# Attention over user histories on one core: negative maxima as the bias of the exponential, one mask in four built by VectorE, and a reordered start and tile end

## The edit

VectorE widens the maxima with a factor of -1 and transposes them to `minus_max` in SBUF; ScalarE takes the exponentials of the two chunks in two instructions with that as bias, whose second result is the sum, so that VectorE's subtraction and its reduction of the exponentials are gone. The mask matrices of groups 4, 8, ... 44 are built by VectorE in one instruction (`expand_marks`) instead of marks on VectorE and an expansion on GpSimd. GpSimd's fetches of gate values move by a step. At the end of a tile TensorE projects the values after the attention sums of its step instead of ahead of them, and what follows on VectorE and ScalarE comes a step later. At the start the counts and scales are made ahead of the copies of the weights, and ScalarE takes three of the seven copies of the turned logs. The diff, cut to its core:

```diff
+
+
+def by_vector(group):
+    return group % 4 == 0 and 4 <= group < 48
+
+
+def vector_masks(end):
+    return sum(by_vector(group) for group in range(end))
...
             def step(i):
                 if i.inside(0, GROUPS):
                     multiply(i, 0)
-                if i.inside(0, 4 - FIRST_TILES):
-                    fetch_gate_values(i + FIRST_TILES)
-                if i.const % GROUPS_PER_TILE == 2 and i.per(GROUPS_PER_TILE).inside(0, TILES - 4):
-                    fetch_gate_values(i.per(GROUPS_PER_TILE) + 4)
+                if i.inside(1, 5 - FIRST_TILES):
+                    fetch_gate_values(i - 1 + FIRST_TILES)
+                if i.const % GROUPS_PER_TILE == 2 and i.inside(4, GROUPS) and (i.per(GROUPS_PER_TILE) + 3).inside(0, TILES):
+                    fetch_gate_values(i.per(GROUPS_PER_TILE) + 3)
                 if i.const % GROUPS_PER_TILE == 3 and i.inside(0, GROUPS):
                     fetch_windows((i - 3).per(GROUPS_PER_TILE))
-                if (i + 2).inside(0, GROUPS):
+                if (i + 2).inside(0, GROUPS) and not by_vector(i.const + 2):
                     build_mask_weights(i + 2)
                 if i.inside(0, GROUPS):
                     multiply(i, 1)
...
+            def copy_turned_logs(n):
+
+                first, end = TURNS[n]
+                act.wait_ge(logs_turned, n + 1)
+                nc.scalar.activation(
+                    logs_p[:, :, first:end].rearrange("p m j -> p j m"),
+                    attn_ps[n % 2][:, 0:P * (end - first)].rearrange("p (j m) -> p j m", m=ALL_CHUNKS), ACT.Copy)\
+                    .then_inc(logs_copied_a, 1)
+
...
                     ins.then_inc(scored_a, 1)
 
             def exponentials(g):
-                act.wait_ge(shifted, g.times(1, 1))
-
-                if g.due(1):
-                    act.wait_ge(exp_sums_ready, g.times(1))
+                act.wait_ge(gmax_spread, g.times(1, 1))
+
                 if g.due(1):
                     act.wait_ge(attn_w_ready, g.times(1))
-                nc.scalar.activation(exps[:, :, :], raw[g.const % 2][:, :, :], ACT.Exp).then_inc(exps_ready, 1)
+                if g.due(1, -1):
+                    act.wait_ge(attn_sums_ready, g.times(1, -1))
+                for c in range(CHUNKS):
+                    ins = nc.scalar.activation(exps[:, c, :], raw[g.const % 2][:, c, :], ACT.Exp,
+                                               bias=minus_max[:, g.const % 2, c:c + 1],
+                                               accum_out=exp_sums[:, g.const % 2, c:c + 1])
+                ins.then_inc(exps_ready, 1)
 
...
                 if behind:
                     sum_products(i - 1, 1, 3, 10)
-                if place == 0 and (i - 8).inside(0, GROUPS):
-                    inverse_deviation(Step(k - 2))
                 if place == 3 and (i - 7).inside(0, GROUPS):
                     copy_attended_t(Step(k - 1))
...
                     exponentials(i - 1)
                 if place == 0 and (i - 8).inside(0, GROUPS):
+                    inverse_deviation(Step(k - 2))
+                if place == 1 and (i - 9).inside(0, GROUPS):
                     store(Step(k - 2))
...
@@ -569,7 +591,15 @@
             copy_sums(Step(0))
             copy_mean(Step(0))
             copy_query(Step(0))
-            run_steps(step, 0, GROUPS + 4)
+            copy_turned_logs(1)
+            sum_products(Step(0), 0, 0, 4)
+            copy_turned_logs(3)
+            sum_products(Step(0), 0, 4, SP_[0])
+            copy_sums(Step(1))
+            copy_mean(Step(1))
+            copy_query(Step(1))
+            copy_turned_logs(5)
+            run_steps(step, 1, GROUPS + 5)
             act.wait_ge(stored, 16 * TILES)
 
 
...
                 pe.wait_ge(consts_built, 17)
-                pe.wait_ge(weights_loaded, 16 * 3)
-                pe.matmul(max_ps[:, 0:D], wq_sb, wk_sb, start=True, stop=True).then_inc(weights_ps, 1)
-                pe.transpose(turn_ps[:, 0:D], wv_sb, ident[:, :]).then_inc(weights_ps, 1)
-                pe.wait_ge(weights_ready, 2)
                 pe.wait_ge(scale_chain, 4)
                 pe.matmul(scales_ps, spread_scale, group_of, start=True, stop=True).then_inc(scales_spread, 1)
                 pe.matmul(cnt_ps, spread_cnt, tile_of, start=True, stop=True).then_inc(scales_spread, 1)
+                pe.wait_ge(weights_loaded, 16 * 3)
+                pe.matmul(sums_ps[:, 0:D], wq_sb, wk_sb, start=True, stop=True).then_inc(weights_ps, 1)
+                pe.transpose(turn_ps[:, 0:D], wv_sb, ident[:, :]).then_inc(weights_ps, 1)
...
 
                 if n == 0:
-                    pe.wait_ge(mask_w_ready, g.times(1, 1))
+                    if by_vector(g.const):
+                        pe.wait_ge(vector_mask_ready, vector_masks(g.const + 1))
+                    else:
+                        pe.wait_ge(mask_w_ready, g.times(1, 1) - vector_masks(g.const + 1))
                     if g.due(1):
                         pe.wait_ge(sums_copied, g.times(1))
+                    else:
+                        pe.wait_ge(weights_ready, 2)
                 pe.wait_ge(x_loaded[g.const % X_SLOTS][n], g.per(X_SLOTS).times(16, 16))
...
                     masked_sums(i + 1, 1)
-                if i.const % GROUPS_PER_TILE == 3 and (i - 7).inside(0, GROUPS):
-                    project_values((i - 7).per(GROUPS_PER_TILE))
                 if attend:
                     attention_sums(g, 0, 8)
...
                     turn_attended(i - 3)
+                if i.const % GROUPS_PER_TILE == 3 and (i - 7).inside(0, GROUPS):
+                    project_values((i - 7).per(GROUPS_PER_TILE))
 
             prepare()
             masked_sums(Step(0), 0)
             masked_sums(Step(0), 1)
             turn_sums(Step(0))
             queries(Step(0))
-            turn_logs(0)
-            turn_logs(1)
-            run_steps(step, 0, GROUPS + 4)
+            for n in range(4):
+                turn_logs(n)
+            run_steps(step, 0, GROUPS + 5)
 
 
         @block.vector
...
-                        .then_inc(marks_ready, 1)
+                    dve.wait_ge(mask_w_ready, g.times(1, -1) - vector_masks(g.const - 1))
+                values, bound, _ = row_marks(g)
+                nc.vector.tensor_tensor(marks[g.const % 2][:, :, :], values,
+                                        bound.rearrange("p (c j) -> p c j", c=1).to_broadcast([P, CHUNKS, J]),
+                                        ALU.is_gt).then_inc(marks_ready, 1)
+
+            def expand_marks(g):
+
+                dve.wait_ge(sums_ready, g.times(1, -1))
+                values, _, bound = row_marks(g)
+                size = CHUNKS * J
+                nc.vector.scalar_tensor_tensor(
+                    out=mask_w[g.const % 2][:, :, :, :].rearrange("p c j b -> p (c j) b"),
+                    in0=values.rearrange("p c (j b) -> p (c j) b", b=1).to_broadcast([P, size, USERS_PER_CHUNK]),
+                    scalar=bound, in1=own_ps.rearrange("p (j b) -> p j b", j=1).to_broadcast([P, size, USERS_PER_CHUNK]),
+                    op0=ALU.is_gt, op1=ALU.mult).then_inc(vector_mask_ready, 1)
 
             def score(g, c, j):
...
             def widen_maxes(g):
                 dve.wait_ge(gmax_ready, g.times(1, 1))
-                nc.vector.tensor_copy(gmax_wide[:, :].rearrange("p (b t) -> p b t", t=BLOCKS),
-                                      gmax.rearrange("p (b t) -> p b t", t=1)
-                                      .to_broadcast([P, SQUARE // BLOCKS, BLOCKS])).then_inc(gmax_widened, 1)
+                nc.vector.tensor_scalar(gmax_wide.rearrange("p (b t) -> p b t", t=BLOCKS),
+                                        gmax.rearrange("p (b t) -> p b t", t=1)
+                                        .to_broadcast([P, SQUARE // BLOCKS, BLOCKS]), -1.0, None, ALU.mult)\
+                    .then_inc(gmax_widened, 1)
 
             def spread_maxes(g):
                 dve.wait_ge(gmax_widened, g.times(1, 1))
-                nc.vector.transpose(gmax_p, gmax_wide[:, :]).then_inc(gmax_spread, 1)
-
-            def shift(g):
-                dve.wait_ge(gmax_spread, g.times(1, 1))
-                nc.vector.tensor_tensor(raw[g.const % 2][:, :, :], raw[g.const % 2][:, :, :],
-                                        gmax_p[:, 0:CHUNKS].rearrange("p (c j) -> p c j", j=1)
-                                        .to_broadcast([P, CHUNKS, J]), ALU.subtract).then_inc(shifted, 1)
...
                     ALU.mult).then_inc(attn_w_ready, 1)
 
-                if g.due(1):
-                    dve.wait_ge(attn_sums_ready, g.times(1))
-                nc.vector.tensor_reduce(exp_sums[:, :], exps[:, :, :], AX_X, ALU.add).then_inc(exp_sums_ready, 1)
-
             def invert_denominators(k):
                 dve.wait_ge(attn_sums_ready, k.times(GROUPS_PER_TILE, GROUPS_PER_TILE))
...
             def copy_weights():
                 dve.wait_ge(weights_ps, 2)
```

(99 more changed lines are left out.)

7 lines of the change are left out of this document (1 added, 6 removed).

## What the kernel has to compute

```python
decay = exp(-alpha * age) * mask
mean_hist = (items * mask).sum(1) / (mask.sum(1) + 1e-6)
q = mean_hist @ Wq.T                                # k = items @ Wk.T, v = items @ Wv.T
scores = (q . k) * scale + log(decay + 1e-12)       # masked entries: -inf
attn = softmax(scores); long_term = attn . v
short_term = mean of the (up to) 5 items that end at the mask count
g = sigmoid([mean popularity, mean age of the same 5] @ gate_w.T + gate_b)
user = g * short_term + (1 - g) * long_term
out = layernorm(user) * gamma + beta
```

## Baseline

| what | value |
|---|---|
| timed runs | 648.25 us median (647.82 to 648.77) |
| the profiled execution | 649.1 us, its span 647.2 us, granted TensorE clock 0.952 |
| VectorE (DVE) busy | 576.6 us, 89% |
| GpSimd (POOL) busy | 558.2 us, 86% |
| TensorE (PE) busy | 544.6 us, 84% |
| ScalarE (ACT) busy | 525.6 us, 81% |
| data moved | 220.08 MB, mean 340 GB/s |
| chain that ended last | PE 31%, POOL 24%, ACT 23%, DVE 10%, issue 9%, DMA 2% |

### Profiler output for the unedited kernel

One profiled execution on the slowest core, in us unless ns is written; L12 is line 12 of the kernel. 1 busy time (PEld: TensorE's weight loads), 2 busy tenths in 40 slices (PEclk: granted clock), 3 DMA queues, 4 the chain that ended last, 5 costly groups with the idle time before them and its releaser, 6 DMA issues.

```text
span 647.2 us, 24956 instructions
## 1 busy us (share of the span) xinstructions
PE 544.6 (84%) x7744; PEld 360.8 (56%) x7744; DVE 576.6 (89%) x4694; ACT 525.6 (81%) x3161; POOL 558.2 (86%) x262
## 2 busy tenths in 40 slices
PE   0658998989889897997989899898988988999875
PEld 0434665646556565664656466564655646666643
DVE  2799898998969899896999979899798999999995
ACT  3166897979879697987979779796989988999993
POOL 5499998998978899898999979899799989999980
PEclk9998798989979899997999989798999999999989
DMA  8999798998979899897999979799799999999500
GB/s 291 412 407 355 307 404 314 392 388 321 398 272 397 308 398 387 300 401 274 403 355 390 399 260 398 269 415 383 302 399 350 397 397 341 393 384 405 201 23 8
DMA packets 42035, 220.08 MB, mean 340 GB/s; under 512 B 5168, under 2 KB 7856, under 8 KB 41776
## 3 DMA queue, kind: packets, MB, share of 16 engines
q1 hardware_dynamic: 36144, 211.80, 83.4%
q0 software_dynamic: 2304, 5.33, 2.2%
q10 hardware_dynamic: 3456, 1.38, 0.8%
HBM read 217.44 MB, written 1.05 MB: 338 GB/s over the span
## 4 chain that ended last, share of the span: by engine, by line
PE 31%; POOL 24%; ACT 23%; DVE 10%; issue 9%; DMA 2%; ACTq 0%; POOLq 0%; DVEq 0%
ACT products L467 18%; POOL products L366 14%; PE attn_ps L598 14%; PE sums_ps L598 5%; DVE unused_v L789 5%; POOL mask_w L376 5%; PE query_ps L634 4%; PE turn_ps L623 4%; POOL pop_win L391 3%; POOL age_win L391 2%; PE turn_ps L686 2%; DMA products<-in_L_rec_Wv_dram 2%; ACT attended L486 1%; DVE attn_w L848 1%; PE max_ps L696 1%
## 5 line engine op out<-in xcount | busy, mean ns | idle before, releaser
L366 POOL TENSOR_TENSOR products<-x,query_sb 128x1408 f32<-128x1408 f32 x128 | 407.7, 3192 | 43.3 <-ACT products L467 43.1
L467 ACT ACTIVATE products<-products 128x128 f32<-128x128 f32 x1408 | 413.5, 298 | 38.8 <-POOL products L366 36.2
L789 DVE CUSTOM_DVE_ANT_0 unused_v<-x,query_ps 128x128 bf16<-128x128 f32 x1792 | 420.1, 280 | 2.4 <-ACT query_sb L516 2.4
L467 ACT ACTIVATION_READ_ACCUMULATOR products<-products 128x1 f32 x1408 | 268.0, 190 | 0.0
L598 PE MATMUL attn_ps<-x,attn_w 128*32 128x256 f32 (+1 forms) x3328 | 239.3, 400 | 13.9 <-DVE attn_w L848 13.9
L598 PE MATMUL sums_ps<-x,mask_w 128*32 128x256 f32 (+1 forms) x3328 | 199.9, 377 | 1.9 <-POOL mask_w L376 1.8
L598 PEld LDWEIGHTS sums_ps<-x,mask_w 128*32 128x32 f32 (+1 forms) x3328 | 136.9, 110 | 48.7 <-issue 3.2
L598 PEld LDWEIGHTS attn_ps<-x,attn_w 128*32 128x32 f32 (+1 forms) x3328 | 103.5, 113 | 84.8 <-DVE attn_w L848 20.1
L789 DVE DVE_READ_ACCUMULATOR2_ANT raw<- 128x1 f32 x1792 | 148.4, 83 | 0.0
L376 POOL TENSOR_TENSOR mask_w<-marks,own 128x800 f32<-128x800 f32 x64 | 99.4, 1553 | 8.3 <-DVE marks L773 4.5
L848 DVE TENSOR_TENSOR attn_w<-exps,vector_ps 128x800 f32<-128x800 f32 x64 | 62.9, 983 | 11.8 <-ACT exps L479 11.7
(11 more groups left out here) (115 smaller groups left out, 366.3 us busy)
## 6 DMA issues: line engine op xcount, KB each, us to landing
x<-in_r_hist_items_dram SPq DMA_DIRECT2D x64, 1664.0 KB, 7.6
x<-in_r_hist_items_dram SPq DMA_DIRECT2D x64, 1536.0 KB, 11.3
x<-in_r_hist_age_hours_dram SPq DMA_DIRECT2D x1, 1600.0 KB, 9.7
out_dram<-result ACTq DMA_DIRECT2D x16, 64.0 KB, 3.9
attn_w<-in_r_hist_mask_dram SPq DMA_DIRECT2D x1, 400.0 KB, 5.1
pop_win<-n_r_hist_popularity_dram,row_idx POOLq DMA_INDIRECT x16, 5.8
age_win<-in_r_hist_age_hours_dram,row_idx POOLq DMA_INDIRECT x16, 5.9
window<-in_r_hist_items_dram,row_idx POOLq DMA_INDIRECT x16, 6.0
```

What stands on the lines that cost most here:

```text
L366: nc.gpsimd.tensor_tensor(products[c][:, :, :], x[g.const % X_SLOTS][:, c, SV[c]:J, :], query_sb[g.const % 2][:, c:c + 1, :].to_broadcast( ...
L467: ins = nc.scalar.activation(products[c][:, j, :], products[c][:, j, :], ACT.Copy, accum_out=raw[g.const % 2][:, c, SV[c] + j:SV[c] + j + 1])
L789: ins = nc.vector.tensor_tensor_reduce(unused_v[:, UNUSED_BLOCK * (block % UNUSED_BLOCKS) + at, :], x[g.const % X_SLOTS][:, c, j, :], quer ...
```

## On the chip

Run time went down by 3.3%.

The changed kernel takes 627.89 us (median of 4 runs, 626.09 to 629.04) where the kernel before took 648.51 us in the same comparison: a ratio of 0.9674, 95% interval 0.964 to 0.9709. Some executions of a kernel fall into a slower state, and every ratio is taken over the fast ones alone, so that it need not be the ratio of two medians. The profiled execution is the fastest of the four, with a span of 624.3 us against 647.2 us.

A forecast was written before the change was run, and what follows sets the result against it. No single engine sets the pace between start and tail; waits once a tile hold the middle back, with DMA near its limit. Savings of 21 + 2 + 6 = 29 us off 648 give 619 us, range 605 to 636.

The forecast's parts named there:

- the start: At the start, row indices some 7 us earlier move GpSimd's fetches and the first products forward; counted as 6 us.
- the first 48 groups: Groups with gate-value fetches: overlapping savings at GpSimd and TensorE counted as 0.45 us a group, 21 us.
- the last 16: The last 16 groups, where fetches of gate values have ended: 2 us saved.
- 17 us of masks: In fetching steps, one GpSimd mask of 1.55 us in four goes, 11 times: 17 us.
- 29 us of waits: At tile ends, TensorE's wait for the turned attention values goes: 2 us each in 14 tiles, 29 us.
- 13 to 19 us on ScalarE: Each group: second exponential and two sum reads add 0.2 to 0.3 us, 13 to 19 us, partly in idle time.
- The relief of VectorE: Each group: VectorE loses the subtraction and the reduction, 0.2 us each, 26 us over 64 groups.
- The other side: ScalarE passes its added 0.3 us a group on, 19 us, hiding the savings: about 655 us; chance of slower 0.05.

## Afterwards

### Why the prediction was right, and which terms it mis-sized

The forecast was 619 us with a range of 605 to 636; the kernel before took 648.5 us and the changed one 627.9 us (ratio 0.9674, 0.964 to 0.9709). The direction was right, and the gain came out at 21 us instead of 29 us. The forecast put 6 us at the start, 21 us in the first 48 groups and 2 us in the last 16. The 21 us were counted and not summed: 17 us of masks and 29 us of waits that overlap, less 13 to 19 us on ScalarE, allow some 10 to 33 us. That the middle came near 21 us is therefore partly luck.

**The main cause of the gain is two things that came once a tile: a mask of GpSimd's and a wait of TensorE's.** With GpSimd building all the masks again and the rest of the change kept, the kernel took 642.05 us (ratio 0.99), so that the eleven masks on VectorE are worth 14.7 us. With the end of a tile put back it took 644.79 us (ratio 0.9894), so that the later projection, with what follows it, is worth 14.3 us. Each of the two alone is two thirds of the whole gain; the single parts (14.7 + 14.3, 4.4 for the start, less 8.3 for the exponentials, below) add to 25 us, and the whole gain is 21 us, a difference within the intervals of these runs.

**The mask: 17 us of work, 14.7 us of time.** The forecast took one 1.55 us mask in four from GpSimd, in the steps in which it also fetches gate values. Nearly all of it reached the time, as forecast. That GpSimd was on the path there is argued from this size: its share of the chain that ended last does not show it, 24% before, 33% after and 31% with the masks put back. In the stretch from 60 to 480 us GpSimd did 93 of its large products in the whole change, 89 before. VectorE's mask takes 0.98 us, as forecast from the attention matrix's 983 ns.

**The projection: 29 us of wait, 14.3 us of time.** TensorE stood 2 us per tile ahead of the projection until ScalarE had copied the turned attention values; that wait fell from 29.0 to 1.8 us. The forecast took its saving to be the wait. But TensorE now waits for ScalarE's copied sums instead, 67.6 us in 520 us where it had been 41.1 us in 540 us, and the two waits together are as long as before (70.1 and 69.4 us). What fell is TensorE's busy time for the same matmuls: 544.6 us before, 529.9 us after, 544.3 us with the end of a tile put back.

The forecast left out TensorE's clock. In the kernel before it fell to the lower of its two levels behind nine of ten such waits, and the 40 matmuls that follow took 4.78 us behind one of these, against 3.21 us behind the one wait without a fall. By an estimate from these two, nine falls are 14 us of TensorE's time. From 60 to 480 us the granted clock was 0.93 before, 0.98 after and 0.96 with the end of a tile put back. How much of the 14.3 us came by the clock and how much by the wait itself no run separates. The clock is not all of the gain: the fastest of the timed executions of the kernel before took 642.96 us at a mean clock of 0.965, and the changed kernel 629.04 us at 0.964, in another comparison.

**The start: 6 us forecast, 4.4 us by itself.** The counts made ahead of the weights' copies bring the first large product 5.3 us forward on the kernel before and the end 4.4 us (1.5 to 7.3). In the whole change the first product comes 6.4 us earlier, and the first group's attention matrix 7.4 us, where the counts alone gave 1.8 us. So the other edits at the start, the later fetches and the turned logs copied by ScalarE, seem to have a part in it.

**The exponentials: the term that was too small.** The forecast put ScalarE's added work at 0.2 to 0.3 us a group, 13 to 19 us, and thought part of it hidden in idle time. Measured, the pair with its two sums takes 0.59 us where one exponential took 0.14 us: 0.45 us a group, 29 us. A 25-element exponential with a sum moves ScalarE on by 0.30 us, as much as a 128-element copy with a sum, and that copy was in the trace before, at 0.29 us. The relief of VectorE was too large in the forecast: 0.2 us each for subtraction and reduction, 26 us, are the times of the instructions, but each moved VectorE on by only 0.12 us, 15 us in all. Taking this part alone back, with the spread maxima in PSUM, gave 620.85 us (ratio 0.9546, 0.9478 to 0.9614): the part that gives the change its name costs 8.3 us. That it is not the whole 29 us is probably because VectorE, which gets its part back then, is busy 98% of the stretch from 60 to 480 us and holds the pace in place of ScalarE.

**The last sixteen groups** were forecast 2 us faster, and there the shortfall arose, as two traces read: VectorE began the attention matrix of the 45th group 28.2 us earlier than before (473.86 to 445.68 us), the forecast's 27 us for start and middle, and that of the last group only 22.9 us earlier (636.54 to 613.66 us). There was little to win: in the kernel before these groups have no fetches of gate values, and from 480 to 600 us the wait ahead of the projection was only 3.4 of its 29.0 us. But they do have the longer exponentials. With the exponentials put back the lead fell by 1.5 us over the same groups instead of 5.3 us. These are readings of single executions; no run took this stretch alone.

**The other side** that the forecast named, ScalarE passing its added work straight on, is what happened in small: 8 us of it, not 19. Its 655 us do not follow from its terms, since 648 and 19 are 667 us, and 661 us after the 6 us of the start. It needed the savings at masks and tile ends to hide behind ScalarE; taking them back one at a time cost 14.7 and 14.3 us, so they did not.

What stays open: the later fetches of gate values and the turned logs copied by ScalarE were not tried by themselves, the clock was not held apart from the waits, and whether the bias or the sum of the exponentials costs more in time was not settled (with VectorE summing, ratio 0.9615, 0.9548 to 0.9683).

### What to carry to other kernels

Where several engines are each busy about 90%, look for what happens once in several steps: a long operation beside a fetch, or a wait at the head of an engine's order, was worth 14 us each here. When TensorE's waits change, read its granted clock in the same stretch. Before work is moved between two engines that are both nearly full, price it on both by the distance to the next instruction in the timeline, not by its elements or its own time, and ask which of the two has more left: here 0.24 us a group taken from VectorE cost ScalarE 0.45 us, and the kernel 8 us. An experiment that puts work back must also put its operands back into the same memory.

### What the runs showed of the hardware that was not expected

A 50-element subtraction on VectorE took 199 ns (190 to 211) with one operand in SBUF and one in PSUM, and 1387 ns in the mean (196 to 4159) with both in SBUF, in a kernel where GpSimd was busy 79% of the span. There 61 of the 64 subtractions took over 0.3 us, and each of these ended within 0.1 us of the end of a GpSimd product or mask. The kernel went from 620.85 us (ratio 0.9546) to 689.16 us (ratio 1.0609) between these two forms, which differ in little more than the memory in which the spread and the widened maxima lie; 64 subtractions of 1.19 us more are 76 us, enough to account for it. The Trainium skill, in "SBUF — State Buffer", section "SBUF: two separate sides", says that a VectorE operation with two SBUF inputs and a GpSimd operation that reads SBUF exclude each other for a whole instruction. These two runs agree, 1387 against 199 ns, although the second operand was only two numbers per partition, broadcast.

TensorE's clock fell to 0.50 of full within 2 us of nine of ten projections for which TensorE had stood 2.0 to 2.4 us, and the 40 matmuls that follow took 4.78 us in one such place and 3.21 us where it did not fall.
